# Decoder layer: key ranking on VectorE by integer indices, reordered around the gated products; low halves of units 1 to 13 on GpSimd

## What was changed

The low halves of units 1, 3, 5 and 7 move from VectorE to GpSimd, so that VectorE keeps those of 0, 14 and 15. The row comparison of each tile reads the unsigned integer indices themselves instead of a float copy; one cast of all tiles' indices, later, takes the place of eight. Each tile's comparison comes after its own search (and after the gated product) and not after the next tile's. The product of unit 9 and the exponents' subtraction move ahead of the pair replacement, that of unit 10 ahead of the selection, that of unit 11 ahead of the three steps of the counts, and that of unit 12 ahead of the wait for the exponentials.

```diff
-        pool_units = (2, 4, 6, 8, 9, 10, 11, 12, 13)
+        pool_units = tuple(range(1, 14))
...
                 note(V.max_index(i8[:, t, 0, :], v8[:, t, 0, :], rt[:, t, 0, :]))
-                link(V.max_index(i8[:, t, 1, :], v8[:, t, 1, :], rt[:, t, 1, :]))
-                V.tensor_copy(f8[:, t, :, :], i8[:, t, :, :]).then_inc(s["best_keys_ready"], 1)
+                V.max_index(i8[:, t, 1, :], v8[:, t, 1, :], rt[:, t, 1, :]).then_inc(s["best_keys_ready"], 1)
...
-                V.tensor_tensor(rk[:, t, :, :], bc(iota_f[:, :], 1, TK), bc(f8[:, t, 1, :], 2, NK),
+                V.tensor_tensor(rk[:, t, :, :], bc(iota_f[:, :], 1, TK), bc(i8[:, t, 1, :], 2, NK),
                                 ALU.is_equal).then_inc(s["rank_rows_ready"], 1)
 
             for t in range(NT):
                 best_keys(t)
                 if t >= 1:
-                    rank_rows(t - 1)
                     hidden(t + 1)
-            rank_rows(NT - 1)
+                rank_rows(t)
             link(V.tensor_tensor(pair[:, :, :, :], bc(v8[:, :, 0, :], 3, TK), bc(v8[:, :, 1, :], 2, TK), ALU.add))
             for t in range(NT):
                 note(V.max(m8[:, t, :], pair[:, t, :, :].rearrange("p a b -> p (a b)")))
+            hidden(9)
             dve.wait_ge(s["vector_done"], n[0])
+            V.tensor_tensor(ew[:, :, :, :].rearrange("p t a b -> p t (a b)"),
+                            pair[:, :, :, :].rearrange("p t a b -> p t (a b)"), bc(m8[:, :, 0], 2, TK * TK),
+                            ALU.subtract).then_inc(s["exp_arguments_ready"], 1)
             for t in range(NT):
                 note(V.match_replace(pair_r[:, t, :, :].rearrange("p a b -> p (a b)"), m8[:, t, :],
                                      pair[:, t, :, :].rearrange("p a b -> p (a b)"), LOWEST))
-            dve.wait_ge(s["vector_done"], n[0])
-            hidden(9)
-            V.tensor_tensor(ew[:, :, :, :].rearrange("p t a b -> p t (a b)"),
-                            pair[:, :, :, :].rearrange("p t a b -> p t (a b)"), bc(m8[:, :, 0], 2, TK * TK),
-                            ALU.subtract).then_inc(s["exp_arguments_ready"], 1)
             V.tensor_tensor(ex[:, :, :], rt[:, :, 0, 0:TK], bc(v8[:, :, 0, 0], 2, TK), ALU.subtract
                             ).then_inc(s["exp_arguments_ready"], 1)
             V.tensor_tensor(ey[:, :, :], rt[:, :, 1, :], bc(v8[:, :, 1, 0], 2, NK), ALU.subtract
                             ).then_inc(s["exp_arguments_ready"], 1)
+            hidden(10)
+            dve.wait_ge(s["vector_done"], n[0])
             link(V.tensor_tensor(sel[:, :, :, :], pair_r[:, :, :, :], pair[:, :, :, :], ALU.not_equal))
             link(V.tensor_reduce(cnt[:, :, :], sel[:, :, :, :], AX.X, ALU.add))
-            hidden(10)
+            dve.wait_ge(s["best_keys_ready"], NT)
+            link(V.tensor_copy(f8[:, :, :, :], i8[:, :, :, :]))
+            hidden(11)
 
             link(V.tensor_tensor(tmp[:, :, :, :], bc(f8[:, :, 0, :], 2, TK),
                                  view(iota_f[:, 0:TK], [[0, NT], [1, TK], [0, TK]]), ALU.is_equal))
             link(V.tensor_tensor(tmp[:, :, :, :], tmp[:, :, :, :], bc(cnt[:, :, :], 2, TK), ALU.mult))
             V.tensor_reduce(cx[:, :, :], tmp[:, :, :, :], AX.X, ALU.add).then_inc(s["counts_ready"], 1)
             dve.wait_ge(s["counts_ready"], 1)
-            hidden(11)
+            hidden(12)
 
             dve.wait_ge(s["expert_exp_ready"], 3)
             link(V.tensor_tensor(ew[:, :, :, :], ew[:, :, :, :], sel[:, :, :, :], ALU.mult))
-            hidden(12)
             link(V.tensor_reduce(zs[:, :], ew[:, :, :, :], AX.XY, ALU.add))
             link(V.reciprocal(rz[:, :], zs[:, :]))
             V.tensor_tensor(ex[:, :, :], ex[:, :, :], bc(rz[:, :], 2, TK), ALU.mult).then_inc(s["ex_scaled"], 1)
```

## What the kernel has to compute

```python
queries = (hidden_states @ W_q).reshape(2, n, RETRIEVAL // 2)
routing = jnp.einsum('tnd,tdk->tnk', queries, keys)
scores2, idx2 = jax.lax.top_k(routing, TOP_K)            # TOP_K = 8
all_scores = (sx[:, :, None] + sy[:, None, :]).reshape(n, TOP_K * TOP_K)
all_idx = (ix[:, :, None] * NUM_KEYS + iy[:, None, :]).reshape(n, TOP_K * TOP_K)
scores, pk = jax.lax.top_k(all_scores, TOP_K)
indices = jnp.take_along_axis(all_idx, pk, axis=-1)      # clipped to 511 by the gather
ew = jax.nn.silu(jnp.einsum('nh,nkh->nk', x, down_embed[indices])) * jax.nn.softmax(scores, axis=-1)
experts_states = jnp.einsum('nk,nkh->nh', ew, up_embed[indices])
mlp = jax.nn.silu(x @ gate_w) * (x @ up_w) @ down_w
return mlp + experts_states
```

## The kernel as it stood

| | |
|---|---|
| time, median of 3 runs | 248.62 us (248.53 to 248.66) |
| the profiled execution's own time | 247.51 us |
| its span in the profile | 245.8 us |
| TensorE (matmul) busy | 230.3 us, 94% of the span |
| VectorE busy | 190.8 us, 78% |
| GpSimd busy | 144.2 us, 59% |
| ScalarE busy | 125.2 us, 51% |
| mean granted TensorE clock | 0.995 of full |

### Profiler output for the unedited kernel

How to read it: one execution, slowest core, us unless ns; L and a number is a source line. 1 busy time by engine, 2 the same in 40 slices (tenths; PEclk the granted TensorE clock), 3 DMA queues, 4 the chain that set the end, 5 groups by cost and what they waited for, 6 DMA issues and landing times.

```text
span 245.8 us, 5611 instructions
## 1 busy us (share of the span) xinstructions
PE 230.3 (94%) x2112; PEld 189.1 (77%) x2112; DVE 190.8 (78%) x475; ACT 125.2 (51%) x297; POOL 144.2 (59%) x214
## 2 busy tenths in 40 slices
PE   7669999999999999999799999999999999999991
PEld 2556868686767776779699888888886989999990
DVE  3698879898789856799799438999999967666644
ACT  3467485958676675545571976344674321111100
POOL 5869186859494859865888890222446553444301
PEclk9999999999999999999999999999999999999997
DMA  6997000000000027420000000000000000000011
GB/s 152 389 350 212 4 5 0 3 0 3 3 0 4 3 55 290 167 92 3 1 0 4 0 3 1 0 0 0 3 1 0 0 3 0 21 24 21 24 43 43
DMA packets 9226, 11.84 MB, mean 48 GB/s; under 512 B 880, under 2 KB 8048, under 8 KB 9200
## 3 DMA queue, kind: packets, MB, share of 16 engines
q1 hardware_dynamic: 8912, 11.21, 13.7%
q10 hardware_dynamic: 288, 0.27, 0.6%
HBM read 10.43 MB, written 1.05 MB: 47 GB/s over the span
## 4 chain that ended last, share of the span: by engine, by line
PE 68%; DVE 10%; POOL 7%; issue 6%; ACT 5%; DMA 2%; SPq 0%; POOLq 0%; ACTq 0%; DVEq 0%
PE ps L1236 10%; PE ps L1237 10%; PE ps L1235 10%; PE ps L1379 7%; PE ps L1245 6%; PE ps L1453 5%; PE ps L1341 3%; PE ps L1362 3%; PE ps L1325 2%; DMA w_k<-in_L_attn_Wk 2%; ACT xnT L609 2%; PE ps L1476 2%; PE ps L1523 1%; PE ps L1585 1%; ACT qT_hi L644 1%
## 5 line engine op out<-in xcount | busy, mean ns | idle before, releaser
L451 POOL TENSOR_SCALAR_AFFINE_SELECT pT<-pT 128x512 f32<-128x512 f32 x32 | 24.1, 779 | 22.0 <-ACT pT L653 22.0
L1379 PE MATMUL ps<-kv,toep 128*128 128x288 f32 x96 | 30.0, 422 | 1.2 <-ACT Y L666 1.1
L576 POOL TENSOR_TENSOR hT_lo<-gs,hT_hi 128x512 fp32r<-128x512 f32 x9 | 12.2, 1353 | 30.4 <-ACT hT_hi L806 30.4
L925 DVE TENSOR_REDUCE negmax<-ps 128x4 bf16<-128x512 f32 x32 | 19.9, 683 | 2.9 <-PE ps L1297 2.8
L666 ACT COPY Y<-ps 128x320 f32<-128x320 f32 x32 | 14.4, 449 | 14.3 <-PE ps L1379 14.2
L1379 PEld LDWEIGHTS ps<-kv,toep 128*128 128x128 f32 x96 | 16.3, 189 | 5.8 <-issue 3.3
L653 ACT ACTIVATE pT<-ps 128x512 f32<-128x512 f32 x32 | 17.3, 600 | 4.8 <-PE ps L1325 4.8
L801 ACT ACTIVATE gs<-ps 128x512 f32<-128x512 f32 x16 | 9.6, 599 | 19.7 <-PE ps L1237 19.6
L571 POOL TENSOR_TENSOR rstd<-var,power 128x1 f32<-128x1 f32 x8 | 4.4, 548 | 25.4 <-DVE var L1189 25.4
L856 ACT CAST cT_hi<-ps 128x512 fp32r<-128x512 f32 x8 | 4.7, 587 | 27.8 <-PE ps L1585 27.8
L1235 PE MATMUL ps<-down_hi,hT_lo 128*128 128x256 f32 x64 | 18.1, 283 | 0.0
(11 more groups left out here) (219 smaller groups left out, 737.3 us busy)
## 6 DMA issues: line engine op xcount, KB each, us to landing
toep<-in_L_xattn_ssm_kernel SPq DMA_DIRECT2D x4, 512.0 KB, 10.3
kk<-in_ctx SPq DMA_DIRECT2D x1, 1152.0 KB, 9.4
gate_sb<-in_L_ffn_gate_w SPq DMA_DIRECT2D x1, 1024.0 KB, 5.2
up_sb<-in_L_ffn_up_w SPq DMA_DIRECT2D x1, 1024.0 KB, 8.5
down_sb<-in_L_ffn_down_w SPq DMA_DIRECT2D x1, 1024.0 KB, 5.6
out<-y_out SPq DMA_DIRECT2D x8, 128.0 KB, 1.7
x_sb<-in_x SPq DMA_DIRECT2D x1, 768.0 KB, 10.9
deT<-in_L_ffn_down_embed SPq DMA_DIRECT2D x1, 512.0 KB, 7.5
```

What stands on the lines that cost most here:

```text
L451: nc.gpsimd.affine_select(out=pT[:, r, :, :, :].rearrange("p t e q -> p (t e) q"), in_=pT[:, r, :, :, :].rearrange("p t e q -> p (t e) q") ...
L576: nc.gpsimd.tensor_tensor(hT_lo[:, m, 512 * g:512 * (g + 1)], gs[:, u % 3, :], hT_hi[:, m, 512 * g:512 * (g + 1)], ALU.subtract).then_inc( ...
L925: V.tensor_reduce(negmax[:, r, 0:KC * 2], sc_ps[:, r, :].rearrange("p (h k) -> p h k", k=P), AX.X, ALU.max, negate=True).then_inc(s["max_r ...
L1379: last = M(conv_ps.rearrange("p (b n) -> p b n", n=NPR)[:, :, 0:NU], toep[:, h, d * P:(d + 1) * P], kv[:, h // 2 % 2, k, h % 2, :, :, :].r ...
```

## Forecast, written ahead of the run

TensorE was taken to set the time where the change acts. Unit 14's product some 1.2 us late, less 0.4 us absorbed by its second wait, gave +0.8 us: 249.4 us, range 248.1 to 250.6.

## On the chip

The kernel now needs 1.2% more time.

The changed kernel took 251.04 us (median of 6, 249.41 to 251.19); the kernel before, timed beside it, 248.01 us (247.03 to 248.66). The ratio is 1.0117, interval 1.0089 to 1.0145: about 2.9 us slower, where +0.8 us was predicted. One thing is needed to read these numbers: executions of the kernel before fall into two groups, near 247.1 us (mean granted clock about 0.995) and near 248.6 us (about 0.988), which fits a fall of TensorE's clock near 122 us, ahead of anything that the change touches, that the trace of the changed kernel shows and the one trace of the kernel before does not.

What follows compares the result with a forecast made beforehand.

Steps and rivals of the forecast that it cites:

- the sum: Ahead of the expert products: unit 14's product some 1.2 us late, less 0.4 absorbed by TensorE's second wait, gives +0.8 us.
- the foreseen 0.8: Whole kernel: the change was predicted to make it 0.8 us slower, at 249.4 us.
- The two terms that were there: Unit 14's product on VectorE some 1.2 us late; TensorE's wait for the second tile's weighted experts absorbs 0.4 us.
- the place and the late products: TensorE unbroken through the gated products; on VectorE, unit 12's product near 184.9 and unit 14's some 1.2 us late.
- two waits: TensorE after the gated products: 0.5 us for unit 14's product, 0.4 us for the second tile's weighted experts.
- the four added low halves: GpSimd steps that exclude two-operand VectorE steps from SBUF: four more collide, as one comparison took 1.78 us against 0.69.
- nothing to win: VectorE already keeps up there; at most about 0.9 us to gain, and the second wait grows if only the first goes.
- The strongest case for a gain: Freed 2.4 us of VectorE and lucky gaps bring unit 14's product before 189; both waits vanish, 247.7 us; chance of faster 0.14.

## Review

### Why the prediction was right in direction and wrong in size

**Main cause.** Moving the gated product of unit 11 ahead of the three count steps made VectorE idle 1.17 us for that unit's SiLU and pushed its later steps into GpSimd's low halves. Unit 14's product came 1.65 us later, TensorE stood idle 2.2 us instead of 0.5, and after that its granted clock was 0.50 for about 3.4 us, in which the expert products took 1.54 us more. With that one product moved back the kernel took 247.22 us (ratio to the kernel before 0.9996, 0.9965 to 1.0027); the changed kernel took 251.04.

**The step that failed: the sum, which has no term for TensorE's clock.** The prediction took unit 14's product to come 1.2 us late, let a later wait of TensorE, 0.4 us for the second tile's weighted experts, absorb 0.4 of it, and so came to +0.8 us. It priced TensorE's wait by its length alone, and left out what the clock does afterwards. With the wait filled by nine products that nobody reads, the clock stayed at 1.00 and the kernel took 248.31 us, 1.0047 times the kernel before (1.0018 to 1.0076), that is 0.4 to 1.9 us slower: the foreseen 0.8 lies inside. The missing term is thus the clock, 1.54 us in the profiled execution. The two terms that were there were both too small, and in part made up for each other: the product came 1.65 us late and not 1.2 (one more step ran into a low half, 1.71 us for 0.69), and 0.68 us was given back and not 0.4, together +0.97 us. With the four low halves back on VectorE and the order of the change kept, three executions of ten ran at a mean clock of 0.998 and took 247.96 to 248.30 us, about 1 us more than the 247.1 us near which the kernel before ran at a mean clock of about 0.995: that is the late product without the fall of the clock. The profiled executions add up to 1.65 + 1.54 - 0.68 = 2.5 us, within the interval of the measured ratio (2.2 to 3.6 us). That the rest of the median's difference comes from how often the clock dips near 122 us is argued, not shown.

**The level of the clock.** Behind the wait the expert products started 0.43 us apart at a granted clock of 0.50, and 0.23 us apart once it was 1.00 again: the lower of TensorE's two levels, 1.2 GHz, between stretches at the upper, 2.4 GHz. The Trainium skill, "TensorE: Matmul & The Clock Gate", Part 1 on the clock gate, has these two levels and says that activity releases the throttle; the trace agrees, with TensorE at work from 192.93 us and the clock at 1.00 from 196.6.

**Right: the place and the late products.** The prediction had TensorE without a break up to the end of the gate and up products, with at most 0.9 us to be won in two waits; that held. It put the end of unit 12's product near 184.9; it came at 185.95, which is 184.96 after the 0.99 us that this execution was late already. It put unit 14's product 1.2 us late, by the same idle time and collision that the trace shows; 1.65 was measured.

**Right, but without a price: the four added low halves.** The prediction counted them among the costs. They do collide: VectorE's eight comparisons took 5.5 us before and 11.5 after. One line for the comparison, before and after (min/median/max in ns):

```profile
L1114 DVE TENSOR_TENSOR rk<-iota_f,f x8: 677/684/687, 150.6 to 170.3; 128x512 bf16<-128x512 f32 x8
```

```profile
L1113 DVE TENSOR_TENSOR rk<-iota_f,i x8: 691/1506/1789, 150.5 to 171.0; 128x512 bf16<-128x512 f32 x8
```

But the stretch has room for it: TensorE ran without a break through it (25.00 of the 25 us from 150 to 175), and the last comparison ended only 0.5 us later than before (172.46 us less the 0.99 us that this execution was late already, against 170.97). With the four low halves back on VectorE and the order of the change kept, the kernel took 250.92 us, with the same wait of 2.2 us.

**The rule behind the collisions.** In these traces a VectorE step with two operands in SBUF, or a small cast from SBUF to SBUF, that starts while a GpSimd step is under way ends only after it (1.67 us instead of 0.69 for the second count step; 0.37 us instead of 0.17 for the index cast at 156.59 in the kernel before, beside a low half that ended at 156.93), and a gated product with one operand in PSUM does not (0.69 us from 183.32 in the kernel before, inside a low half that ran from 183.10 to 184.43). The Trainium skill, "GPSIMD Engine Reference", section Specifications, says that GpSimd's SBUF interfaces are shared with VectorE, with contention for instructions with two SBUF inputs or in a two-port mode; the trace agrees with it here.

**Right: nothing to win.** The strongest case for a gain was that freed VectorE time brings unit 14's product forward. With the old order and all the rest of the change the kernel took 247.19 us (ratio 0.9997, 0.9967 to 1.0026). VectorE had the time, but its last small multiplication ahead of that product (two SBUF operands, 0.17 us in the changed kernel) takes 0.49 us there, until GpSimd's low half of unit 13 has ended. That low half follows ScalarE's rounding, and ScalarE's SiLU just ahead of that waits for TensorE. In the kernel before the same step took 0.57 us, until the same low half had ended. The product stays at 189.5 by the clock of the trace before.

### What to carry to other kernels

Before a step that waits for another engine is moved ahead of steps that do not, compare when its input arrives with when the engine gets there: here 1.2 us of idle time, and two collisions it led into, made the product that TensorE waits for 1.65 us late. Work taken off an engine is worth something only if the engine's next fixed point is not set elsewhere; look for the last wait or stretched step ahead of the instruction that matters. And price a longer idle time of TensorE by its length and by the granted clock of the stretch behind it.

### What the runs showed of the hardware

An idle time of 0.5 us ahead of the expert products left the clock at 1.00, and one of 2.2 us was followed by 0.50 for about 3.4 us in the profiled execution, although TensorE was busy throughout that stretch. With the idle time filled by products that nobody reads, the clock stayed at 1.00. The fall does not come in every execution: with the four low halves back on VectorE, where the profile shows the same wait of 2.2 us, three executions of ten had a mean clock of 0.998, too high for such a stretch, and took 247.96 to 248.30 us, against 250.91 to 251.16 us for the six at 0.984. The same was seen near 122 us, behind a wait of 1.7 us that is in all six kernels profiled here: in three of the six traces the clock fell to 0.50 (in that of the changed kernel it was 0.50 from 122 to 124 us), and in the other three, that of the kernel before among them, it stayed at 1.00. What decides between the two is not shown.
